# Distances: programs of four engines without loops, rows asked for by one queue in parts of three, first key columns loaded early

### Which function is being tuned?

```python
def _l1(q, k, v):
    d = jnp.sum(jnp.abs(q[:, :, None, :] - k[:, None, :, :]), axis=-1)
    return jnp.einsum('bnm,bme->bne', jax.nn.softmax(-d, axis=-1), v)
```

### What was edited?

The programs of SyncE, GpSimd, ScalarE and VectorE are written out for all 512 tiles, with constants in the waits. TensorE keeps one loop over groups of four tiles in place of two nested ones. ScalarE's rows are asked for by SyncE's queue, in five parts of three columns in place of four parts by ScalarE itself; within a pass SyncE asks for them behind the store of the last tile but one. GpSimd's rows come in two parts. At the start the key columns of the first four tiles are loaded alone, ahead of the rows; the other key columns follow behind the rows. The presets of PSUM and SBUF, the two empty copies ahead of the first tile and GpSimd's gate operation are gone; the last sum of a tile on VectorE counts on a semaphore of its own.

The diff, cut; most removed lines stand in the kernel above.

```diff
     LEAD = 2
     BIG = 3.4028234e38
     PERIOD = N_FRONT + N_BACK
-    CHAIN = TILES * PERIOD
-    CHAIN0 = PERIOD
+    STEPS = PERIOD - 1
+    CHAIN = TILES * STEPS
+    PASSES = 2 * HELD
+    ALL = PASSES * TILES
+    EARLY = 4
     assert N_FRONT == N_BACK and RING * N_SCALAR % TURN == 0
-    PARTS = [(0, 4), (4, 8), (8, 12), (12, N_SCALAR)]
+    PARTS = [(n, n + 3) for n in range(0, N_SCALAR, 3)]
     SOME = N_FRONT // 2
+    P_PARTS = [(0, 3), (3, N_POOL)]
...
         p_max = a.sb("p_max", [P, 3, QW])
-        gate = a.sb("gate", [P, 1])
         acc = a.sb("acc", [P, 2, QW])
...
-        pq_in = a.sem("pq_in")
+        pq_in = a.pair("pq_in")
...
+        early_in = a.sem("early_in")
...
+        acc_done = a.sem("acc_done")
...
         block = a.block()
         ks_tiles = ks.rearrange("(t p) m -> p t m", p=P)
+        def rows_of(first, count, h):
+            i = h // 2
+            return rows2[first:first + count, i * QW:(i + 1) * QW].partition_broadcast(P)
         @block.sync
         def _(sp):
             out_tiles = out.rearrange("(t p) n -> p t n", p=P)
+            def load_keys(batch, half, first=0, early=False):
+                tiles = slice(first, EARLY if early else TILES)
+                for sb, at, count, ready in ((dks_sb[:, half, :, :], FRONT_AT[half], PERIOD, dks_in[half]),
+                                             (aks_sb[:, half, :, :], E + SCALAR_AT[half], N_SCALAR, aks_in[half]),
+                                             (less_sb, 2 * E, 2, less_in)):
+                    if half == 0 or ready is not less_in:
+                        sp.dma_start(sb[:, tiles, :], ks_tiles[:, batch * TILES + tiles.start:batch * TILES + tiles.stop,
+                                                               at:at + count]
+                                     ).then_inc(early_in if early else ready, 16)
+            def load_front(part, h):
+                n = SOME * part
+                sp.dma_start(fq_sb[:, n:n + SOME, :], rows_of(FRONT_AT[h % 2] + n, SOME, h)).then_inc(fq_in[part], 16)
+            def load_back(part, h):
+                n = SOME * part
+                sp.dma_start(bq_sb[:, n:n + SOME, :], rows_of(BACK_AT[h % 2] + n, SOME, h)).then_inc(bq_in[part], 16)
+            def load_scalar(part, h):
+                first, end = PARTS[part]
+                sp.dma_start(aq_sb[:, first:end, :], rows_of(SCALAR_AT[h % 2] + first, end - first, h)
+                             ).then_inc(aq_in[part], 16)
+            def place(g):
+                i, t = g // (2 * TILES), g % TILES
+                return out_tiles[:, i * QT:(i + 1) * QT, t * P:(t + 1) * P]
+            def leave(g):
+                u = g % RING
+                sp.wait_ge(d_copied, 2 + g + 1)
+                sp.dma_start(place(g), d_sb[:, u, :, :]).then_inc(stored[u], 16)
+                if g + 3 < ALL and (g + 3) // TILES % 2:
+                    b = (g + 3) % RING
+                    if g:
+                        sp.wait_ge(stored[b], 16 * ((g - 1) // RING + 1))
+                    sp.dma_start(d_sb[:, b, :, :], place(g + 3)).then_inc(back_in[b], 16)
+            load_keys(0, 0, early=True)
+            for part in range(2):
+                load_front(part, 0)
+            for part in range(len(PARTS)):
+                load_scalar(part, 0)
+            for part in range(2):
+                load_back(part, 0)
+            load_keys(0, 0, first=EARLY)
+            load_keys(0, 1)
+            for h in range(PASSES):
+                for t in range(TILES):
+                    if h + 1 < PASSES:
+                        last = TILES - 1
+                        if t == last - 3:
+                            sp.wait_ge(chain, CHAIN * h + N_FRONT + STEPS * (last - 1) + 2 * SOME - 1)
+                            load_front(0, h + 1)
+                            sp.wait_ge(chain, CHAIN * h + N_FRONT + STEPS * last)
+                            load_front(1, h + 1)
+                        if t == last - 2:
+                            sp.wait_ge(chain, CHAIN * h + N_FRONT + STEPS * last + SOME)
+                            load_back(0, h + 1)
+                            sp.wait_ge(acc_done, TILES * (h + 1))
+                            load_back(1, h + 1)
+                        if t == last:
+                            for part, (first, end) in enumerate(PARTS):
+                                sp.wait_ge(abs_done, N_SCALAR * (TILES * h + last) + end)
+                                load_scalar(part, h + 1)
+                    leave(TILES * h + t)
+                batch = 2 * h // PASSES
+                if h % 2 == 0 and batch < (2 * h + 4) // PASSES < B:
+                    load_keys(batch + 1, 0)
+                if h % 2 and batch < (2 * h + 2) // PASSES < B:
+                    load_keys(batch + 1, 1)
             for u in range(RING):
...
-                with sp.Fori(0, LOOP - 1) as j:
-                    for u in range(RING):
-                        leave(i, half, j, u, {} if half == 0 else {(u - 1) % RING: j + 1 if u else j})
-                j = LOOP - 1
-                last_front = CHAIN0 + CHAIN * h + CHAIN - N_BACK - PERIOD
...
-                sp.wait_ge(stored[u], 16 * (2 * HELD * LOOP + 1))
+                sp.wait_ge(stored[u], 16 * (ALL // RING))
...
             pool.wait_ge(preset, 1)
             def load_keys(batch):
                 pool.dma_start(pks_sb[:, :, :], ks_tiles[:, batch * TILES:(batch + 1) * TILES,
                                                          POOL_AT[0]:POOL_AT[0] + 2 * N_POOL]).then_inc(pks_in, 16)
+            def load_rows(part, h):
+                first, end = P_PARTS[part]
+                pool.dma_start(pq_sb[:, first:end, :], rows_of(POOL_AT[h % 2] + first, end - first, h)
+                               ).then_inc(pq_in[part], 16)
+            def tile(h, t):
+                g = TILES * h + t
                 u = t % RING
+                half = h % 2
+                sums = N_POOL * g
+                maxes = (N_POOL - 1) * g
                 k2 = [pks_sb[:, t, half * N_POOL + n:half * N_POOL + n + 1] for n in range(N_POOL)]
                 def larger(n, to):
+                    if t == 0:
+                        for part, (first, _) in enumerate(P_PARTS):
+                            if n == first:
+                                pool.wait_ge(pq_in[part], 16 * (h + 1))
                     return pool.tensor_scalar(to, pq_sb[:, n, :], BIG, k2[n], ALU.min, ALU.max)
                 def add(n):
                     pool.wait_ge(sum_done, sums + n)
                     pool.tensor_tensor(p_acc[:, u, :], p_acc[:, u, :], p_max[:, n % 3, :], ALU.add
                                        ).then_inc(sum_done, 1)
+                    if t == TILES - 1 and h + 1 < PASSES:
+                        for part, (_, end) in enumerate(P_PARTS):
+                            if n == end - 2:
+                                pool.wait_ge(max_done, maxes + end - 1)
+                                load_rows(part, h + 1)
+                if t == 0 and h % (PASSES // B) == 0:
+                    pool.wait_ge(pks_in, 16 * (h // (PASSES // B) + 1))
+                if g >= RING:
+                    pool.wait_ge(p_turned, g - RING + 1)
+                if g:
+                    pool.wait_ge(sum_done, sums)
                 larger(0, p_acc[:, u, :]).then_inc(sum_done, 1)
                 larger(1, p_max[:, 1, :]).then_inc(max_done, 1)
                 for n in range(2, N_POOL):
                     add(n - 1)
                 add(N_POOL - 1)
...
+            load_keys(0)
+            for part in range(len(P_PARTS)):
+                load_rows(part, 0)
+            for h in range(PASSES):
                 for t in range(TILES):
+                    tile(h, t)
+                if (h + 1) % (PASSES // B) == 0 and h + 1 < PASSES:
+                    pool.wait_ge(sum_done, N_POOL * TILES * (h + 1))
+                    load_keys((h + 1) // (PASSES // B))
...
         def _(pe):
-            pe.sem_inc(turned, TURNED0)
-            pe.sem_inc(p_turned, RING)
-            pe.sem_inc(acc_turned, 2)
             pe.wait_ge(preset, 1)
             def turn(par, src, start, stop):
...
                                    skip_group_check=True)
                 return mm
-            def tile(h, j, u):
-                g = TILES * h + RING * j + u
-                last = isinstance(j, int) and u == RING - 1
-                pe.wait_ge(d_copied, EMPTY + g - 1)
+            def tile(j, u):
+                g = RING * j + u
+                pe.wait_ge(d_copied, g + 1)
                 for n in range(N_SCALAR):
                     if n == LATE:
-                        pe.wait_ge(sum_done, 1 + N_POOL * (g + 1))
+                        pe.wait_ge(sum_done, N_POOL * (g + 1))
                         turn(u % 2, p_acc[:, u, :], False, False).then_inc(p_turned, 1)
-                        pe.wait_ge(chain, CHAIN0 + CHAIN * h + N_FRONT + PERIOD * (RING * j + u)
```

(186 more changed lines are left out.)

45 lines of the change are left out of this document (removed).

### What did one profiled run look like?

The page is one execution under the profiler, slowest core; times in us unless marked ns, Lnnn a source line. Parts: engine busy times, 40 slices in busy tenths (PEclk is TensorE's granted clock), DMA queues, the critical chain, the costliest instruction groups (busy, mean ns, idle before and its releaser), DMA issues. The chain is left out here.

```text
span 14772.3 us, 294038 instructions
## 1 busy us (share of the span) xinstructions
PE 13767.2 (93%) x102400; PEld 12275.1 (83%) x102400; DVE 12111.0 (82%) x15424; ACT 11536.1 (78%) x13749; POOL 8180.1 (55%) x5750
## 2 busy tenths in 40 slices
PE   8999659999999999999999999999999978898699
PEld 6878449999999999999999999998888867787466
DVE  3444669999999999999999999998888889676444
ACT  3323349999999999999999999999777778898122
POOL 0000359999999999999999999997000000000100
PEclk9999779999999999999999999999999999999799
DMA  2010441332223313313322222232000045000300
GB/s 99 16 33 15 123 123 42 104 91 84 69 85 93 89 55 101 105 34 109 95 76 73 87 90 73 73 97 77 20 19 19 25 168 213 24 24 19 107 30 24
DMA packets 1109574, 1072.39 MB, mean 73 GB/s; under 512 B 133216, under 2 KB 986400, under 8 KB 1100400
## 3 DMA queue, kind: packets, MB, share of 16 engines
q1 hardware_dynamic: 1023056, 760.95, 16.9%
q0 software_dynamic: 54176, 178.83, 4.0%
q10 hardware_dynamic: 31744, 125.83, 2.6%
HBM read 677.04 MB, written 388.43 MB: 72 GB/s over the span
## 5 line engine op out<-in xcount | busy, mean ns | idle before, releaser
L1573 ACT ACTIVATE distances_diff<-distances_aq,distances_aks 128x1024 f32<-128x1024 f32 x7680 | 8028.8, 1240 | 243.6 <-PE distances_d_ps L1530 126.5
L1530 PE MATMUL distances_d_ps<-ident,distances_diff 128*128 128x128 f32 x61440 | 7238.9, 276 | 225.5 <-DVE distances_d L1644 96.0
L1530 PEld LDWEIGHTS distances_d_ps<-ident,distances_diff 128*128 128x128 f32 x61440 | 6720.6, 142 | 677.5 <-ACT distances_diff L1573 435.0
L1477 POOL TENSOR_TENSOR distances_p_acc<-distances_p_acc,distances_p_max 128x1024 f32<-128x1024 f32 x2048 | 4900.1, 2393 | 49.0 <-POOL distances_p_acc L1477 0.9
L1609 DVE SCALAR_TENSOR_TENSOR distances_m_ps<-distances_fq,distances_dks,distances_m_ps 128x1024 f32<-128x1024 f32 x2560 | 3282.0, 1282 | 11.2 <-DMA distances_fq<-rows 8.6
L1609 DVE SCALAR_TENSOR_TENSOR distances_m_ps<-distances_bq,distances_dks,distances_m_ps 128x1024 f32<-128x1024 f32 x2560 | 3280.5, 1281 | 9.7 <-DMA distances_bq<-rows 7.3
L1472 POOL TENSOR_SCALAR distances_p_max<-distances_pq,distances_pks 128x1024 f32<-128x1024 f32 x2048 | 2291.0, 1125 | 0.0
L873 DVE TENSOR_TENSOR l_t<-l_t_ps,l_t 128x512 fp32r<-128x512 f32 x1024 | 690.5, 687 | 345.8 <-ACT l_t L926 342.8
L399 PE MATMUL attend_o_ps<-attend_v,attend_t 128*128 128x256 f32 x4096 | 957.4, 379 | 0.0
L926 ACT CAST products_t<-products_t_ps 128x512 fp32r<-128x512 f32 x1024 | 595.9, 583 | 441.3 <-PE products_t_ps L775 369.3
L705 POOL DMA_DIRECT2D attended<-l_o x64 | 45.6, 713 | 1610.4 <-DVE l_o L895 1563.8
(11 more groups left out here) (191 smaller groups left out, 17508.8 us busy)
## 6 DMA issues: line engine op xcount, KB each, us to landing
dist<-distances_d SPq DMA_DIRECT2D x512, 512.0 KB, 3.7
distances_d<-dist SPq DMA_DIRECT2D x256, 512.0 KB, 5.0
l_s<-dist SPq DMA_DIRECT2D x32, 4096.0 KB, 12.2
distances_aq<-rows ACTq DMA_DIRECT2D x48, 2048.0 KB, 13.5
distances_fq<-rows SPq DMA_DIRECT2D x32, 1536.0 KB, 13.0
distances_bq<-rows SPq DMA_DIRECT2D x32, 1536.0 KB, 14.9
distances_pq<-rows POOLq DMA_DIRECT2D x16, 2560.0 KB, 19.9
parts<-project_sT POOLq DMA_DIRECT2D x64, 576.0 KB, 4.4
```

The costliest lines, as they stand in the source:

```text
L1477: pool.tensor_tensor(p_acc[:, u, :], p_acc[:, u, :], p_max[:, n % 3, :], ALU.add).then_inc(sum_done, 1)
L1530: mm = pe.matmul(d_ps[:, par, t * P:(t + 1) * P], src[:, t * P:(t + 1) * P], ident[:, :], is_transpose=True, start=start and t * P % BANK ...
L1573: act.activation(diff[:, (N_SCALAR * t + n) % TURN, :], aq_sb[:, n, :], ACT.Abs, bias=aks_sb[:, half, t, n:n + 1], scale=0.5).then_inc(abs ...
```

### How long did it take before?

| what | before |
|---|---|
| time, median of 3 runs (lowest to highest) | 14776.42 us (14774.7 to 14777.5) |
| profiled execution's own time | 14773.8 us |
| span in the trace | 14772.3 us |
| first and last absolute difference of the stage start at | 2100.1 and 10297.5 us |
| ScalarE busy with absolute differences | 8028.8 us, 7680 instructions |
| TensorE busy with their transposes | 7238.9 us, 61440 matmuls |
| VectorE idle until a transpose of TensorE (the two copies out of PSUM, L1641 and L1644) | 28.1 and 100.9 us |
| GpSimd idle until its rows came | 314.8 us, 16 times |

### Faster or slower?

Run time went down by 0.55%.

The changed kernel took 14694.34 us (median of 5 runs, 14689.32 to 14700.41) against 14775.57 us before in the same sessions: a ratio of 0.9945, with a 95% interval of 0.9931 to 0.996. That is 81 us less, where 144 us less had been forecast.

The account below looks back on a forecast made before the run. ScalarE's absolute differences were taken to set the pace inside a pass. Savings of 114 us at pass boundaries and 30 us at the start, together 144 us, gave about 14632 us, range 14575 to 14705 us.

Parts of the forecast that it names:

- Inside a pass ScalarE sets the pace, and the change leaves it alone: Within a pass: ScalarE's absolute differences, 1.044 us each, set the pace; 7680 still cost about 8016 us after the change.
- Between passes 11.6 us are lost, 4 stay, so 7.6 times 15 go, 114 us: At 15 pass boundaries: ScalarE loses 11.6 us each; about 4 us of waiting for rows stay, saving 114 us.
- ScalarE's and TensorE's loop returns vanish, and their time with them: At pass boundaries: outer-loop stops, 8.89 us of issue on ScalarE or 6.08 us behind TensorE, disappear.
- 30 us at the start: At the stage start: keys first and no empty copies remove ScalarE's chain of waits, counted as only 30 us.
- The strongest way to end slower: one queue brings the parts so late that a boundary waits 20 us: At boundaries: SyncE's queue, also storing tiles, delays ScalarE's parts; about 14872 us; slower by over 0.2% given chance 0.06.

### Why was the prediction right in direction and range, while its gain was 1.8 times the measured one?

**The main cause.** Between passes the change took ScalarE's stops at turning loops away, and waits for its next rows took most of their place. Idle time at a boundary went from 9.9 to 7.3 us, not to 4. Two things hold the rows back together. The rows of a pass, 7680 KB, land at the rate of the DMA engines, which were busy 86.6% of the time in a stretch where five parts land, a part of 1536 KB every 4.65 us in two gaps read at one boundary (338 GB/s), while ScalarE uses a part up in 3.1 us: with a third of the bytes left out the kernel took 14598.07 us instead of 14694.34, and ScalarE ran almost without a stop through the boundaries behind the first. And SyncE asks for them behind the store of the last tile but one, so that they start late and behind other bytes: with the same requests put ahead of that store the kernel took 14623.73 us, 71 us less, and the idle time of ScalarE's group fell from 181.4 to 107.6 us, with 2.2 us left at a boundary.

The page "DMA: Bandwidth & Descriptors" of the Trainium skill, section "Where 436 GB/s comes from", puts the limit between HBM and SBUF at about 358 GB/s for one core. The trace's 338 GB/s lies near it; no run here shows which part of the path is the limit.

**Inside a pass ScalarE sets the pace, and the change leaves it alone.** The first half was right. The second was wrong: busy time fell by 30.6 us, and inside a pass one difference took 1.0406 us in place of 1.0437. Most of this comes from an unused tile that the change dropped: allocated again and never touched, it cost 28 us, with 26.6 us more of busy time. It was in the diff as one removed line; no row gave a price for it. That the measured time lies in the forecast's range, 14575 to 14705 us, is luck to this extent: with the tile back the kernel took 14722.75 us, which is above it.

**Between passes 11.6 us are lost, 4 stay, so 7.6 times 15 go, 114 us.** This is the step that failed. The mechanism that was named is the one that acts, rows that land slower than they are used, but the term was mis-sized: 7.3 us of idle time stay, and 39 us went (148.9 to 110.0 us). The 11.6 us came from one boundary; over all 15 the idle time was 9.9 us. The forecast set the landing of one part, 13.5 us, against 15.7 us from its request to the next pass, but the next pass begins 12 differences behind the part's last use, 12.5 us. And its estimate did not add what stands ahead of the parts in the queue, 512 KB stored and, ahead of every second pass, 512 KB loaded back: with the requests ahead of both, 2.2 us stay. It also let the first boundary be like the others, and there VectorE copied the last tile but one so late that the requests went out only when ScalarE's last tile was over: 17.4 us.

**ScalarE's and TensorE's loop returns vanish, and their time with them.** They vanish, but while rows are the limit they are worth little. With ScalarE's loops put back the stage's idle time grew by 3.2 us; with TensorE's nested loops put back it grew by 16.5 us, about 1 us a boundary, and the kernel took 14717.61 us. The stop and the landing run side by side, and mostly the longer one counts: what the returns had cost was largely time in which the rows landed. The forecast allowed 4 us a boundary for that, and 7.3 stayed.

**30 us at the start.** Nearly right: 94.7 us of waits became 71.4 us, 23 less. What binds now is VectorE's first sum, as the forecast said; the rows that it lacks, its second set, are asked for behind all other rows of SyncE's queue.

**The strongest way to end slower: one queue brings the parts so late that a boundary waits 20 us.** It came at one boundary of 15, with 17.4 us. At the other 14 the first request went out 1 to 2 us after the last use of the part that it replaces. That the queue is shared was the smaller part of it: with the requests back on ScalarE's own queue the kernel took 14680.55 us, 14 us less, and its idle time fell at the first boundary (17.4 to 3.5 us) and hardly at the others (92.1 to 89.4 us together). The same page of the Trainium skill says, in "Issuing engines are not separate DMA queues", that DMAs of all engines run on the same 16 DMA engines whichever engine started them. The trace agrees in so far as the waits for rows behind the start, on a queue of their own, were still 56.0 us of 95.1.

**What was not forecast at all: 21 us given back in a later stage.** The two later heads took 1669.4 instead of 1648.2 us with the same code. In the profile ScalarE has small stops of issue there that it did not have before. They go with its own program ahead of the heads: with ScalarE's distances in loops again the heads took 1650.3 us. This loss and the gain from the dropped tile, neither of them forecast, nearly cancel in the total.

Put together for the two profiled executions: 62.2 us less idle time and 30.6 us less busy time of ScalarE, 3 us from a stage start that came earlier (its first request went out at 2036.15 and 2032.94 us), less 22 us behind the stage (4474.8 us from the last difference to the end before, 4496.8 after), is 74 us of the 73.7 that the spans differ.

### What carries over to other kernels?

Before a stop is counted as gain, ask what else would have been waited for in the same microseconds: stops that run beside a transfer are not added to it, and the transfer's end stays. Where a refill is bound by the DMA engines, put its requests ahead of every store or load that can wait, and behind nothing that another engine must finish first. When a diff drops a tile, however small, compare the duration of one unchanged instruction on both sides before its programs are given the credit.

### What was not expected of the hardware?

- Where a buffer lies changes ScalarE's pace by 0.3%: with one more float per partition allocated ahead of its output buffers 471 differences took 491.50 us, without it 490.13 us. By how much the buffers moved is not in the trace, and whether it is ScalarE's writes or their readers was not tried.
- An engine's program in one stage can slow a later stage with unchanged code. ScalarE written out: small stops of issue in the last head, 7.9 us before 26 loads of a function table in 800 us of it, and 21 us on the two heads; in loops: none. The view by lines of that stretch, changed kernel, then ScalarE in loops:

```profile
L949 ACT ACT_TABLE_LOAD x26 | 33.4, 1283 | 8.2 <-issue 7.9
```

```profile
L949 ACT ACT_TABLE_LOAD x27 | 34.6, 1283 | 0.5
```

  The queues that load instructions show a difference there as well (packets, MB, share; from the first to the last output of the two heads, before, changed kernel, ScalarE in loops):

```profile
q14 instruction: 16, 0.13, 0.0%
q14 instruction: 44, 0.36, 0.1%
q14 instruction: 14, 0.11, 0.0%
```

  So in these heads more instructions are loaded when ScalarE's distances are written out. The stops that the profile shows there do not add up to the 21 us, and with ScalarE's requests in its program the heads took 1657.8 us, with 46 such packets. What in the program decides this stays open; its length alone was not tried.
- A loop on TensorE whose body is four tiles runs 128 times, without a stop on ScalarE inside a pass (471 differences in one row), while the outer one of two nested loops cost it 3.00 us at a boundary. With the nested loops another queue that loads instructions (q8) moved 178 packets, 2.92 MB, during the stage, without them 10 packets, 0.16 MB: in the trace the outer return goes with loading code again.
